# hn transposed by DMA and multiplied by W2 ahead of the aggregation with P, degrees beside P, a loop of four steps

**Trace summary.** How to read it: one execution, slowest core, us unless ns; L and a number is a source line. 1 busy time by engine, 2 the same in 40 slices (tenths; PEclk the granted TensorE clock), 3 DMA queues, 4 the chain that set the end, 5 groups by cost and what they waited for, 6 DMA issues and landing times.

```text
span 2086.9 us, 52719 instructions
## 1 busy us (share of the span) xinstructions
PE 2057.0 (99%) x14614; PEld 1142.3 (55%) x14614; DVE 1809.2 (87%) x4642; ACT 1138.8 (55%) x2097; POOL 1347.2 (65%) x2190
## 2 busy tenths in 40 slices
PE   6999999999999999999999999999999999999998
PEld 3555555555555555555555555555555555555554
DVE  7988888888888888888888888888888888888885
ACT  7555555555555555555555555555555555555543
POOL 4666666666666666666666666666666666666643
PEclk9999999999999999999999999999999999999999
DMA  4011111111111111111111110110111111111100
GB/s 161 30 34 40 39 34 34 40 39 34 36 43 34 34 40 39 34 35 39 39 34 37 42 34 34 40 39 34 35 39 39 34 40 39 34 34 40 39 22 26
DMA packets 58343, 82.10 MB, mean 39 GB/s; under 512 B 6736, under 2 KB 23120, under 8 KB 58320
## 3 DMA queue, kind: packets, MB, share of 16 engines
q1 hardware_dynamic: 58320, 81.82, 11.9%
HBM read 48.24 MB, written 33.55 MB: 39 GB/s over the span
## 4 chain that ended last, share of the span: by engine, by line
PE 97%; issue 1%; POOL 0%; DVE 0%; DMA 0%; SPq 0%; ACT 0%; POOLq 0%; DVEq 0%; ACTq 0%
PE ps_c L370 48%; PE ps_y L370 32%; PE ps_c L359 3%; PE ps_t L359 3%; PE ps_t L361 3%; PE ps_t L360 3%; PE ps_c L360 3%; PE ps_c L361 3%; PE ps_a L453 1%; DMA adj_first<-in_adj_dram 0%; PE ps_p L479 0%; PE ps_p L480 0%; SPq L301 0%; PE ps_y L388 0%; PE ps_d L410 0%
## 5 line engine op out<-in xcount | busy, mean ns | idle before, releaser
L753 DVE SCALAR_TENSOR_TENSOR z<-ps_c,dn,b_all 128x512 f32<-128x512 f32 x256 | 189.9, 742 | 156.1 <-PE ps_c L370 156.1
L631 ACT ACTIVATE hn_hi<-h,nm,sc 128x1024 f16<-128x1024 f32 x128 | 158.8, 1241 | 233.8 <-POOL nm L1251 233.8
L1202 POOL TENSOR_TENSOR scr<-x1b,xh 128x512 f32<-128x512 f32 x128 | 278.6, 2177 | 0.7 <-ACT xh L597 0.5
L1143 POOL TENSOR_TENSOR rd<-u,neg_half 128x2 f32<-128x2 f32 x128 | 136.3, 1065 | 202.4 <-DVE u L827 202.4
L558 ACT ACTIVATE h<-z 128x512 f32<-128x512 f32 x256 | 161.0, 629 | 193.9 <-DVE z L753 186.2
L1238 POOL TENSOR_SCALAR u<-st 128x1 f32<-128x1 f32 x128 | 90.6, 708 | 271.2 <-DVE st L952 271.1
L370 PE MATMUL ps_c<-w1h,t1h 128*128 128x512 f16 x1024 | 262.4, 378 | 2.5 <-DVE t1l L932 2.5
L370 PE MATMUL ps_c<-w1l,t1h 128*128 128x512 f16 x1024 | 263.0, 379 | 0.1
L370 PE MATMUL ps_c<-w1h,t1l 128*128 128x512 f16 x1024 | 262.8, 379 | 0.0
L612 ACT ACTIVATE P_hi<-ps_p 128x128 f16<-128x128 f32 x128 | 35.4, 277 | 414.3 <-PE ps_t L361 414.1
L370 PE MATMUL ps_y<-w2h,t2h 128*128 128x512 f16 x1024 | 243.5, 381 | 3.0 <-issue 3.0
(11 more groups left out here) (140 smaller groups left out, 5410.2 us busy)
## 6 DMA issues: line engine op xcount, KB each, us to landing
out_dram<-out_t SPq DMA_DIRECT2D x128, 256.0 KB, 2.0
x_t<-in_x_dram SPq DMA_DIRECT2D x126, 256.0 KB, 2.6
adj_t<-in_adj_dram SPq DMA_DIRECT2D x126, 64.0 KB, 1.8
raw_w<-in_W1T_dram SPq DMA_DIRECT2D x4, 512.0 KB, 6.5
raw_w<-in_W2T_dram SPq DMA_DIRECT2D x8, 256.0 KB, 8.2
raw_w<-in_W_dram SPq DMA_DIRECT2D x4, 256.0 KB, 4.5
b_all<-in_b_dram SPq DMA_DIRECT2D x2, 256.0 KB, 7.8
x_first<-in_x_dram SPq DMA_DIRECT2D x2, 256.0 KB, 7.7
```

The source lines that it names most:

```text
L631: act.activation(hn_hi[:, :], h[:, :], ACT.Identity, bias=nm2[:, m:m + 1], scale=sc2[:, m:m + 1])\
L753: dve.scalar_tensor_tensor(out=z[:, cols], in0=Y1[n][:, :], scalar=dn1[:, m:m + 1], in1=b1_all[:, cols], op0=ALU.mult, op1=ALU.add).then_i ...
L1202: pool.tensor_tensor(scr2[:, g % 2, :], x1b[:, :], xh[:, :], ALU.add).then_inc(s_scr2, 1)
```

**Old kernel.**

| what | value |
|---|---|
| time, median of 3 | 2085.38 us (2084.23 to 2088.61) |
| profiled execution's own time | 2088.66 us |
| its span | 2086.9 us |
| TensorE matmul busy | 2057.0 us (99%), 14614 instructions |
| VectorE busy | 1809.2 us (87%) |
| ScalarE busy | 1138.8 us (55%) |
| GpSimd busy | 1347.2 us (65%) |
| granted TensorE clock, mean | 0.998 |
| chain that ended last | PE 97%, issue 1% |

**Task.**

```python
# x: [128, 128, 512] f32, adj: [128, 128, 128] f32; 128 graphs of 128 nodes
# layer 0
h = relu(layernorm(x))
A_hat = adj + eye                      # L = D^-1/2 A_hat D^-1/2, D = row sums of A_hat
x = x + L @ (h @ W + b)                # W: 512 x 512
# layer 1
xh = relu(layernorm(x))
H = (adj != 0); w = adj[:, 0, :]
Dn = 1 / (H @ w);  Be = 1 / H.sum(axis=1)
conv(y, W, b) = Dn * (H @ (Be * (H^T @ (y @ W^T)))) + b
h  = relu(conv(xh, W1, b1))            # W1: 1024 x 512
hn = layer_norm(h, gamma, beta)
x = x + conv(hn, W2, b2) + xh          # W2: 512 x 1024
```

**Modification.** T2 and Y2 change places. hn_hi and hn_lo (128 nodes x 1024 features, f16) are transposed block by block by two DMAs a graph into hnT_hi and hnT_lo, each with two slots. U = hn W2 is computed from them with 24 matmuls of 512 columns, evacuated as uh and ul, and Y2 = P U is three matmuls of 512 columns. The two columns for the degrees now lie beside HB_hi in one tile and go through TensorE with it. P has four buffers, x and adj have four each, h0's product has a bank of its own, and a step of each engine's loop is unrolled four times, with the semaphore counts computed once an iteration. The orders of all engines and those ahead of and behind the loop are new. The arithmetic of layer 0 is as it was.

```diff
-        hn_hi, hn_lo = sb("hn_hi", [128, DH], F16), sb("hn_lo", [128, DH], F16)
-        t2h, t2l = sb("t2h", [128, DH], F16), sb("t2l", [128, DH], F16)
+        hnT_hi, hnT_lo = sb("hnT_hi", [128, 2 * DH], F16), sb("hnT_lo", [128, 2 * DH], F16)
+        uh, ul = sb("uh", [128, DIN], F16), sb("ul", [128, DIN], F16)
...
-        T0, T1, Y0 = ps_c0, ps_c0, ps_c1
+        T0, T1, Y0 = ps_e, ps_c0, ps_e
...
+            return i + (g + 1) if isinstance(i, int) else count[g + 1]
...
+            with nc.Fori(0, LOOP_TO - LOOP_FROM, 4, engines=(eng_type,), hint_back_edge=True) as i:
+                count = {c: engine.to_reg(i + c) for c in range(LOOP_FROM - 5, LOOP_FROM + 10)}
+                for k in range(LOOP_FROM, LOOP_FROM + 4):
+                    step(i, k)
...
+            def transposed(dst, g, src, loaded):
+                width = src.shape[1]
+                slot = dst[:, g % 2 * width:(g % 2 + 1) * width].rearrange("p (c r) -> p c r", r=128)
+                sp.dma_start_transpose(slot, src[:, :]).then_inc(loaded[g % 2], 16)
+            def do_trh(g, i=0):
+                sp.wait_ge(s_hnh, upto(i, g))
+                wait(sp, s_u, i, g - 2)
+                transposed(hnT_hi, g, hn_hi, s_trh)
...
+            def step(i, k):                      # SyncE
+                do_trh(k - 2, i)
+                do_ldA(k + 3, i)
+                do_trl(k - 2, i)
+                do_st(k - 3, i)
+                do_ldX(k + 3, i)
...
-                aggregate(ps_t2, hn_hi, hn_lo, P_hi[:, m, :], P_lo[:, m, :], range(KH)).then_inc(s_t2, 1)
-                pe.matmul(DEG2, H_T[:, m, :], w_hl[:, m, :], start=True, stop=True).then_inc(s_deg, 1)
-                pe.matmul(PP, HB_hi[:, :], H_T[:, g % 2, :], start=True, stop=False)
-                pe.matmul(PP, HB_lo[:, :], H_T[:, g % 2, :], start=False, stop=True).then_inc(s_p, 1)
+                pe.matmul(ps_p[:, 0:N + 2], H_T[:, m, :], HB_w[:, m, :], start=True, stop=False)
+                pe.matmul(PP, H_T[:, m, :], HB_lo[:, :], start=False, stop=True).then_inc(s_p, 1)
+            def do_U(g, i=0):
+                wait_transposed(pe, s_trh, i, g)
+                with_weights(ps_u[:, :], hnT_hi[:, cols], hnT_lo[:, cols], w2h, w2l, KH, slice(0, DIN),
+                             first=(s_wh[2], s_wl[2]) if at_step(i, g, 0) else None, low=(s_trl, i, g)).then_inc(s_u, 1)
+            def do_Y2(g, i=0):
+                spread(ps_y2[:, :], P_hi[:, r, :], P_lo[:, r, :], uh[:, :], ul[:, :]).then_inc(s_y2, 1)
...
+            def step(i, k):                      # TensorE
+                do_Y0(k, i)
+                do_Y1a(k - 1, i)
+                do_Y1b(k - 1, i)
+                do_U(k - 2, i)
+                do_T0(k + 1, i)
+                do_P(k + 1, i)
+                do_AT(k + 3, i)
+                do_ROW(k + 1, i)
+                do_T1(k, i)
+                do_Y2(k - 2, i)
...
-                wait(act, s_t2, i, g - 1)
+                wait_transposed(act, s_trh, i, g - 1)
                 act.activation(hn_hi[:, :], h[:, :], ACT.Identity, bias=nm2[:, m:m + 1], scale=sc2[:, m:m + 1])
-                act.activation(t2h[:, :], ps_t2[:, :], ACT.Copy, scale=T2_EVAC).then_inc(s_t2h, 1)
+                act.activation(uh[:, :], ps_u[:, :], ACT.Copy, scale=U_EVAC).then_inc(s_uh, 1)
...
-                wait(dve, s_t2, i, g - 1)
+                wait_transposed(dve, s_trl, i, g - 1)
                 dve.tensor_tensor(hn_lo[:, :], hn[:, :], hn_hi[:, :], ALU.subtract).then_inc(s_hnl, 1)
-                dve.scalar_tensor_tensor(out=t2l[:, :], in0=ps_t2[:, :], scalar=T2_EVAC, in1=t2h[:, :],
+                dve.scalar_tensor_tensor(out=ul[:, :], in0=ps_u[:, :], scalar=U_EVAC, in1=uh[:, :],
```

More of the change, by code:

```diff
@@ L52, in bass_adjacency_prenorm_two_layer_gnn_kernel @@
     WR_SCALE = 2.0 ** 11
-    T0_SCALE, T1_SCALE, T2_SCALE = 2.0 ** 3, 2.0 ** 4, 2.0 ** 3
+    T0_SCALE, T1_SCALE = 2.0 ** 3, 2.0 ** 4
     T0_EVAC = T0_SCALE / (A_SCALE * G_SCALE)
     T1_EVAC = T1_SCALE / (P_SCALE * X_SCALE)
-    T2_EVAC = T2_SCALE / (P_SCALE * H_SCALE)
+    U_EVAC = 2.0 ** -14
     W_TOP = 2.0 ** 14
-    C_UNDO = (1.0 / (T0_SCALE * G_SCALE), WR_SCALE / T1_SCALE, WR_SCALE / T2_SCALE)
+    C_UNDO = (1.0 / (T0_SCALE * G_SCALE), WR_SCALE / T1_SCALE, WR_SCALE / (P_SCALE * H_SCALE * U_EVAC))
     LOOP_FROM = 6
-    LOOP_TO = NG - 4
-    assert (LOOP_TO - LOOP_FROM) % 2 == 0 and LOOP_TO > LOOP_FROM
+    LOOP_TO = NG - 6
+    assert (LOOP_TO - LOOP_FROM) % 4 == 0 and LOOP_TO > LOOP_FROM
     ctx = ExitStack()
@@ L172, in bass_adjacency_prenorm_two_layer_gnn_kernel @@
         s_betw, s_vps, s_v = sem("beta_widened"), sem("v_in_psum"), sem("v_ready")
-        s_x = [[sem(f"{own}x_loaded_{m}") for m in (0, 1)] for own in ("", "first_")]
-        s_adj = [[sem(f"{own}adj_loaded_{m}") for m in (0, 1)] for own in ("", "first_")]
+        s_x = [sem(f"x_loaded_{m}") for m in range(4)]
+        s_adj = [sem(f"adj_loaded_{m}") for m in range(4)]
+        s_trh = [sem(f"hn_hi_transposed_{m}") for m in (0, 1)]
+        s_trl = [sem(f"hn_lo_transposed_{m}") for m in (0, 1)]
         s_st = [sem("out_stored_0"), sem("out_stored_1")]
@@ L236, in wait_dma, with adj_of, x_of, wait_transposed @@
                 eng.wait_ge(pair[g % 2], i * 8 + 16 * (g // 2 + 1))
[L238 to L250, removed]
-        def wait_load(eng, sems, i, g):
[L253 to L262, removed]
+        def adj_of(g):
+            return adj_t[:, g % 4, :]
+        def x_of(g):
+            return x_t[:, g % 4, :]
+        def wait_load(eng, sems, i, g):
+            eng.wait_ge(sems[g % 4], i * 4 + 16 * (g // 4 + 1))
+        def wait_transposed(eng, pair, i, g):
+            if not isinstance(i, int) or g >= 0:
+                eng.wait_ge(pair[g % 2], i * 8 + 16 * (g // 2 + 1))
+        def steady(engine, eng_type, step):
+            nonlocal count
+            with nc.Fori(0, LOOP_TO - LOOP_FROM, 4, engines=(eng_type,), hint_back_edge=True) as i:
+                count = {c: engine.to_reg(i + c) for c in range(LOOP_FROM - 5, LOOP_FROM + 10)}
+                for k in range(LOOP_FROM, LOOP_FROM + 4):
+                    step(i, k)
         block = ctx.enter_context(nc.Block())
@@ L268, in _, with row @@
         def _(sp):
+            def row(i, g):
+                if isinstance(i, int):
+                    return bass.ds(i + g, 1)
+                return bass.ds(nc.s_assert_within(i + g, 0, NG - 1, skip_runtime_bounds_check_because="i goes by fours"), 1)
             def load_adj(g, i=0):
-                sp.dma_start(adj_of(g, i), adj[bass.ds(i + g, 1), :, :].rearrange("g n e -> n (g e)"))\
-                  .then_inc(load_sem(s_adj, g, i), 16)
+                sp.dma_start(adj_of(g), adj[row(i, g), :, :].rearrange("g n e -> n (g e)"))\
+                  .then_inc(s_adj[g % 4], 16)
             def load_x(g, i=0):
[L274 to L297, removed]
+                sp.dma_start(x_of(g), x[row(i, g), :, :].rearrange("g n f -> n (g f)"))\
+                  .then_inc(s_x[g % 4], 16)
             def load_weight(n, dst, src, blocks):
@@ L305, in load_row, with load_gamma_beta @@
                   .then_inc(loaded, 16)
-            load_adj(0)
+            def load_gamma_beta():
+                for col, src in ((gam, gamma), (bet, beta)):
+                    sp.dma_start(col[:, :], src).then_inc(s_small, 16)
+            def transposed(dst, g, src, loaded):
+                width = src.shape[1]
+                slot = dst[:, g % 2 * width:(g % 2 + 1) * width].rearrange("p (c r) -> p c r", r=128)
+                sp.dma_start_transpose(slot, src[:, :]).then_inc(loaded[g % 2], 16)
@@ new lines, in do_trh, with do_trl, do_ldA @@
+            def do_trh(g, i=0):
+                settled(sp)
+                sp.wait_ge(s_hnh, upto(i, g))
+                wait(sp, s_u, i, g - 2)
+                transposed(hnT_hi, g, hn_hi, s_trh)
+            def do_trl(g, i=0):
+                settled(sp)
+                sp.wait_ge(s_hnl, upto(i, g))
+                wait(sp, s_u, i, g - 2)
+                transposed(hnT_lo, g, hn_lo, s_trl)
+            def do_ldA(g, i=0):
+                wait(sp, s_at, i, g - 4)
+                wait(sp, s_rs, i, g - 4)
+                load_adj(g, i)
@@ new lines, in do_ldX, with do_st @@
+            def do_ldX(g, i=0):
+                wait(sp, s_h0, i, g - 4)
+                wait(sp, s_h0h, i, g - 4)
+                wait(sp, s_base0, i, g - 4)
+                load_x(g, i)
+            def do_st(g, i=0):
+                sp.wait_ge(s_out, upto(i, g))
+                sp.dma_start(out[row(i, g), :, :].rearrange("g n f -> n (g f)"), out_t[:, g % 2, :])\
+                  .then_inc(s_st[g % 2], 16)
+            def step(i, k):
[4 more added lines that the diff above has]
+                do_ldX(k + 3, i)
@@ L308, in _ @@
+            load_weight(0, raw_w0, W, range(0, 3))
+            load_adj(0)
+            load_weight(0, raw_w0, W, range(3, 4))
+            load_weight(1, raw_w1, W1T, range(0, 3))
```

(231 more changed lines are left out.)

476 lines of the change are left out of this document (159 added, 317 removed).

**Predicted.** TensorE was taken to bound the kernel, so time is its issue intervals plus head and tail: 2085.4 us less 92 (0.72 a graph over 128 graphs) is 1993, plus 10 for exposed path and gaps, 2003 us; range 1975 to 2075 us.

**After the run.** The edit saved 3.1% of the run time.

| | before | after |
|---|---|---|
| time, median | 2085.48 us (2084.23 to 2088.61) | 2020.97 us (2019.36 to 2023.18) |
| ratio, 95% interval | | 0.9689 [0.9672, 0.9706] |
| span of the profiled execution | 2086.9 us | 2019.3 us |
| TensorE matmuls | 14614 | 11798 |
| period of one graph in the loop | 15.93 us | 15.285 us three times, then 15.67; mean 15.38 |

What follows compares the result with a forecast made beforehand.

Steps and rivals of the forecast that it cites:

- That term of the sum: Aggregation with hn on TensorE: 24 matmuls taking 1.35 us a graph become 3 of 512 columns taking 0.65 us.
- the degree product: On TensorE: its own slot, 1003.88 to 1003.91 us, goes; with the aggregation, net 0.72 us less a graph.
- the last term: Transpose path exposed once or twice at the end, small gaps from new orders and waits: 10 us added in all.
- VectorE stays under TensorE: VectorE loses t2l (1.22 us), gains ul (near 0.68): 13.6 us a graph in a period of about 15.4 us.
- the slower case: Transposing DMAs: two a graph at 9 us each, one after the other, period 18 us, about 2352 us; slower 0.17.
- The transposes fit: DMA engines, busy 11% of the middle, fit two transposes easily if they cost like plain transfers, 2.0 to 2.6 us.
- The milder way to no gain: Loads, transposes and stores on one queue leave TensorE waiting 0.7 us a graph: no change; within 0.2% 0.03.

**Why the prediction was right, and where its sum was short.**

**The main cause.** The change is faster because TensorE, which bounds the kernel, issues less. The aggregation of hn was 24 narrow matmuls, 1.35 us a graph; behind the product with W2 it has 512 columns to work on instead of 1024 and is 3 wide matmuls, forecast at 0.65 us. The old kernel with only this done, all other engines' work as it was, fell from 2087.7 to 1999.8 us and its period from 15.93 to 15.23 us: more than the whole change gives. That term of the sum, 0.70 us a graph and with the degree product 0.72, or 92 us, was right: it measured 0.69, and 0.71 for both in the new loop once the two losses below were taken out of it.

**The step that fell short** is the last term: "At the end the path is exposed once or twice, and new orders and waits leave small gaps: I add 10 us in all." By the spans 92 - 67.6 = 24.4 us were given back, and by the medians 27.5. They lie here:

- *The loop's edge, 11 us.* Each turn of four graphs but the last costs TensorE some 0.38 us more than plain periods would, 28 times. The edge lies behind 12 narrow matmuls of 0.056 us and 3 wide ones. With the same order and the edge behind 24 wide matmuls the period is 15.285 us every time and the kernel takes 2010.9 us against 2021.0. That the short matmuls leave the loop's bookkeeping too little to hide behind is the reading that fits; no row shows it.
- *The wait for t0l, 8 us.* Layer 0's product starts 0.07 us late in each graph, since it waits until VectorE has written t0l from T0. Between T0 and that product there is now less work than ScalarE's 0.60 us (t0h) and VectorE's 0.69 us (t0l) need one after the other; VectorE's evacuation of the product with W2, ul, stands ahead of t0l too and ends when t0h does. Before, the product with W2 (5.18 us) stood between T0 and layer 0's product. With t0l cut to half its width, on top of the moved edge, the period fell to 15.22 us and the time to 2004.9 us.
- *The head, some 5.5 us.* By the start of the 8th graph's Y0 TensorE has done 5 of the shorter aggregations and 8 of the degree products, so that start should have come 3.6 us earlier; it came 1.9 later. Some 3 of the 5.5 us are missing in the old kernel with the three wide matmuls too: 3.5 us earlier would be due there, and it was 0.6. In the head TensorE isn't the bound: it is idle for 18.6 us of it before, 20.9 in that kernel and 24.0 after, so a graph there doesn't save its 0.72 us. The sum took all 128 graphs at that price. For the rest: after, the first adj is issued behind three blocks of W, the first transpose of adj on TensorE starts at 6.2 us instead of 2.6, and the first Y0 at 28.9 instead of 21.0. No run changed the order of the loads, so that this is the cause isn't shown.
- *The tail, 0.6 us in the other direction.* Seven aggregations, four degree products and one matmul pair of P fewer are worth 5.1 us there, and it is 5.7 us shorter, although the last transposes cost it 3.6 us. What makes up for those isn't shown; in the old kernel with the three wide matmuls, which has no transposes, the tail is 6.7 us shorter.

11 + 8 + 5.5 - 0.6 = 24 us. The kernels with the new orders start that 8th Y0 between 129.8 and 131.2 us, so the shares of head and tail are good to about 1 us. So it was a good deal of luck that the total came out within 18 us: the main term was worked out and held, while the 10 us for everything else were a guess that covers under half of it, and neither the edge nor the wait for t0l had been named.

**VectorE stays under TensorE:** right. It went from 14.0 to 13.4 us a graph and was busy for 141.7 of 163 us; even at 147.9 of 163, in the old kernel with the three wide matmuls, it held up nobody in the loop. (The forecast took 16.1 us as the period before, here and in the slower case below. It was 15.93; the sum doesn't use it.)

**The transposes fit:** right, and this was the open point of the forecast, which had no row on transposing DMAs. They land in 2.7 and 2.8 us, like plain transfers of the same 256 KB (2.0 to 2.6 us). The forecast's way to a slower kernel needed 9 us each, one after the other. Without the transposes the period is the same to 0.01 us, and the kernel takes 2018.1 us; the 3 us, which the medians alone can't tell from noise, are in the tail by the traces. The Trainium skill, "Advanced Engine Details and Errata", section "X-Bar Transpose (TRN2)", says that transposing DMAs on this chip are as fast as regular ones. By time to landing the trace nearly agrees; by the engines' time it doesn't: the queue took 27.6% of the engines for 149.0 MB with the transposes and 12.4% for 81.8 MB without them, so 15.2% for the 67 MB of the transposes, 1.5 times as much a megabyte.

**The milder way to no gain,** that the order of loads, transposes and stores leaves TensorE waiting 0.7 us a graph, didn't come about: in the loop the DMA queue isn't what TensorE waits for. What there is of such waiting, 0.17 us a graph, is the loop's edge (a quarter of 0.38) and the wait for t0l (0.07).

**What to carry to other kernels.**

Where the matrix engine runs without a gap, count its issue slots: a matmul of 512 moving columns costs 0.216 us, four of 128 columns 0.224. So it is the moving columns that cost, and hardly their grouping: here 24 x 128 = 3072 became 3 x 512 = 1536, because the aggregation was moved to where the features are 512 and not 1024. The order in which a chain of products is multiplied out decides this. Count so only where that engine is the bound, and not in the head. Once such a kernel is gapless, look at two things when its order changes: place the loop's edge behind the longest run of wide matmuls, and put enough matmuls between a product and the one that needs its evacuation (here 0.60 + 0.69 us and the signals). Short stalls of this kind hide in the list of waits, since the matmuls' records overlap; the distance between starts shows them.

**What the runs showed of the hardware that was not expected.**

- The cost of a loop's turn on TensorE depended on where in its order the turn lay: 0.38 us behind 12 short and 3 wide matmuls, 0 behind 5.18 us of wide ones. Four waits fewer, each the second copy of one just met, took 0.1 to 0.2 us off the edge and nothing elsewhere.
- A matmul of 130 moving columns took a slot of 0.057 us, one of 128 took 0.056, so the two degree columns rode along nearly free, and the slot of 0.03 us that they had alone is gone.
- SyncE is occupied for 1.24 us in issuing one transpose of 128 x 1024, and for 0.33 us in issuing a plain load of the same size:

```profile
1010.12 1.24 SPq L295 DMA_TRANSPOSE hnT_lo<-hn_lo  x1
1016.76 0.36 SPq L322 DMA_DIRECT2D out_dram<-out_t  x1
1017.37 0.33 SPq L276 DMA_DIRECT2D x_t<-in_x_dram  x1
```

- GpSimd's instructions, the same 2190, took 1347 us before and 1059 us after. The largest fall is that of the sum of x1b and xh, from 2.18 to 1.27 us each; the sum into base2 rose from 1.28 to 1.48, and some two thirds of the whole fall lie in small instructions of one or two columns, such as qdn, from 0.79 to 0.29 us each. Without the transposes it is 1060 us, so it isn't the DMA; with the old orders and three wide matmuls it is 1351 us. It goes with what runs beside it: in the middle of the trace of before, the sum of x1b and xh has VectorE's hn_lo beside it for 1.1 us, and qdn has hn beside it for nearly all its time; after, neither has. That is an overlap read from the traces, and no run takes one neighbour away alone.
